# Shifted scores ten heads behind the maxima, and query groups finished among the first maxima and later

### Which function is being tuned?

```python
qh = (q @ Wq.T + bq).reshape(B, S, H, Hd).transpose(0, 2, 1, 3)
kh = (k @ Wk.T + bk).reshape(B, S, H, Hd).transpose(0, 2, 1, 3)
vh = (v @ Wv.T + bv).reshape(B, S, H, Hd).transpose(0, 2, 1, 3)
scores = jnp.einsum('bhqd,bhkd->bhqk', qh, kh) / jnp.sqrt(jnp.float32(Hd))
attn = jax.nn.softmax(scores, axis=-1)
out = jnp.einsum('bhqk,bhkd->bhqd', attn, vh)
return out.transpose(0, 2, 1, 3).reshape(B, S, D) @ Wo.T + bo
```

### What was edited?

In attentions 1 and 3 the lag goes from 14 to 10 heads. Of the first half's query groups the fourth is projected after the second head's maxima; VectorE finishes only the first group before the loop and the others after heads 1, 5 and 7. The layer norm of the second half is turned after the third head and its low part is made after head 9. The second half's groups are projected at p = 12, 16, 20 and 24 into bank 7 and finished two heads later. The filling matmuls at p = 2 and 3 are gone, the maxima are turned one step earlier but behind the shifted scores, and the outputs are turned at heads 5 and 9 of a sequence. Attention 2 keeps its order.

```diff
-        LAG = 14
+        LAG = 10
-        Q_AT = (4, 5, 8, 9)
+        Q_AT = (12, 16, 20, 24)
...  TensorE
                     if hf == 1:
-                        pe.wait_ge(A["qe"], pre["qe"] + a + 3)
+                        pe.wait_ge(A["qe"], pre["qe"] + (a + 3 if L == 2 else a + 4))
...
-                for a in range(HGRP):
+                for a in range(HGRP if L == 2 else HGRP - 1):
                     project_queries(0, a, 2 + a)
-                layer_norm(2 * L, (1,))
+                if L == 2:
+                    layer_norm(4, (1,))
...  weigh_values, turn_outputs
-                            pe.wait_ge(A["qe"], pre["qe"] + adds["qe"])
+                            pe.wait_ge(A["qe"], pre["qe"] + HGRP)
...
+                    elif pair == 0:
+                        pe.wait_ge(A["qe"], pre["qe"] + adds["qe"])
...
                     for p in range(NU + LAG):
-                        if p in (2, 3):
-                            keep_busy(6, 2)
                         if p < NU:
                             max_scores(p)
+                        if p == 1:
+                            project_queries(0, HGRP - 1, 2 + HGRP - 1)
+                        if p == 2:
+                            layer_norm(2 * L, (1,))
                         if p in Q_AT:
-                            project_queries(1, Q_AT.index(p), 4 + Q_AT.index(p) % 2)
-                        if p % 4 == 2 and 0 <= (p - 6) // 4 < 4 * B:
-                            turn_max((p - 6) // 4)
+                            project_queries(1, Q_AT.index(p), 7)
                         w = p - LAG
                         if w >= 0:
                             shifted_scores(w)
                             if w >= 5 and w % 4 == 1:
                                 weigh_values(*divmod((w - 5) // 4, 4))
-                            if w >= H and w % H in (6, 7, 12, 13):
-                                turn_outputs(w // H - 1, w % H // 12, w % 6 % 2)
+                            if w >= H and w % H in (5, 9):
+                                for pair in range(2):
+                                    turn_outputs(w // H - 1, w % H // 9, pair)
+                        if p % 4 == 1 and 0 <= (p - 5) // 4 < 4 * B:
+                            turn_max((p - 5) // 4)
...  ScalarE
-                    for a in range(HGRP):
-                        take_queries(1, a, 4 + a % 2)
-                        if a % 2 == 1:
-                            copy_max(a // 2)
+                    copy_max(0)
                     for w in range(NU):
-                        if w % 4 == 0 and (w + 8) // 4 < 4 * B:
-                            copy_max((w + 8) // 4)
+                        if w % 4 == 0 and (w + 4) // 4 < 4 * B:
+                            copy_max((w + 4) // 4)
+                        if w + LAG in Q_AT:
+                            take_queries(1, Q_AT.index(w + LAG), 7)
...  VectorE
-                for a in range(HGRP):
+                for a in range(HGRP if L == 2 else 1):
                     finish_queries(0, a, 2 + a)
-                ln_turned(2 * L, (1,))
+                if L == 2:
+                    ln_turned(4, (1,))
...
-                    if v in (5, 6, 9, 10):
-                        a = (5, 6, 9, 10).index(v)
-                        finish_queries(1, a, 4 + a % 2)
-                    if v >= LAG + H and (v - LAG) % H in (8, 14):
-                        normalise((v - LAG) // H - 1, (v - LAG) % H // 14)
+                    if v in (1, 5, 7):
+                        a = 1 + (1, 5, 7).index(v)
+                        finish_queries(0, a, 2 + a)
+                    if v == 9:
+                        ln_turned(2 * L, (1,))
+                    if v - 2 in Q_AT:
+                        finish_queries(1, Q_AT.index(v - 2), 7)
+                    if v >= LAG + H and (v - LAG) % H in (7, 11):
+                        normalise((v - LAG) // H - 1, (v - LAG) % H // 11)
```

### What does the profiler show before the change?

How to read it: one execution, slowest core, us unless ns; L and a number is a source line. 1 busy time by engine, 2 the same in 40 slices (tenths; PEclk the granted TensorE clock), 3 DMA queues, 4 the chain that set the end, 5 groups by cost and what they waited for, 6 DMA issues and landing times.

```text
span 664.5 us, 11727 instructions
## 1 busy us (share of the span) xinstructions
PE 597.9 (90%) x3413; PEld 437.8 (66%) x3437; DVE 503.4 (76%) x1287; ACT 362.7 (55%) x639; POOL 225.1 (34%) x438
## 2 busy tenths in 40 slices
PE   8898699977999878998999799999996999987996
PEld 5684588746776556874666557888764777654784
DVE  6857779979776357987753579999969788545896
ACT  6326345524666614553566157888833665632885
POOL 4211255422101113532112027898730000111793
PEclk9989989999999979999999899999999999997999
DMA  8224886210000005711001127777310000000771
GB/s 286 63 95 145 180 196 174 75 49 1 5 27 3 26 1 130 183 32 33 5 5 41 33 78 249 238 234 242 107 33 1 3 28 3 3 0 9 251 244 45
DMA packets 33134, 59.06 MB, mean 89 GB/s; under 512 B 6530, under 2 KB 22562, under 8 KB 33084
## 3 DMA queue, kind: packets, MB, share of 16 engines
q1 hardware_dynamic: 32508, 57.43, 29.4%
q10 hardware_dynamic: 576, 1.02, 0.4%
HBM read 53.61 MB, written 4.29 MB: 87 GB/s over the span
## 4 chain that ended last, share of the span: by engine, by line
PE 66%; DVE 17%; ACT 5%; issue 5%; SPq 3%; DMA 3%; POOL 1%; DVEq 0%; ACTq 0%
PE PS L734 11%; PE PS L735 10%; PE PS L736 10%; PE PS L982 5%; PE PS L890 4%; PE PS L965 4%; PE PS L572 3%; DVE negmax L1684 2%; DVE consts L1690 2%; PE PS L997 2%; DVE qst L1644 2%; DVE hid_lo L1590 1%; PE PS L962 1%; PE PS L938 1%; DVE PS L1584 1%
## 5 line engine op out<-in xcount | busy, mean ns | idle before, releaser
L475 POOL TENSOR_TENSOR wpair<-ring,ones_col 128x128 fp32r<-128x128 f32 (+1 forms) x150 | 88.5, 590 | 148.1 <-PE PS L736 123.3
L1268 ACT ACTIVATE pT<-PS 128x512 f32<-128x512 f32 x160 | 92.3, 593 | 50.8 <-PE PS L965 41.5
L1590 DVE TENSOR_TENSOR hid_lo<-PS,hid_hi 128x512 fp32r<-128x512 f32 x150 | 102.3, 682 | 1.8 <-ACT hid_hi L1176 1.3
L1176 ACT ACTIVATE hid_hi<-PS 128x512 fp32r<-128x512 f32 x150 | 89.2, 594 | 18.6 <-DVE PS L1584 18.1
L477 POOL TENSOR_TENSOR wpair<-ring,wpair 128x128 fp32r<-128x128 f32 (+1 forms) x150 | 88.1, 587 | 11.7
L734 PE MATMUL PS<-xhi,wpair 128*128 128x512 f32 x204 | 85.6, 420 | 6.3 <-POOL wpair L477 5.2
L735 PE MATMUL PS<-xlo,wpair 128*128 128x512 f32 x204 | 82.9, 406 | 0.0
L736 PE MATMUL PS<-xhi,wpair 128*128 128x512 f32 x204 | 82.5, 404 | 0.0
L1170 ACT ACTIVATE pT<-PS,ring 128x512 f32<-128x512 f32 x96 | 66.0, 690 | 18.4 <-PE PS L736 17.3
L890 PE MATMUL PS<-kz,qst 128*128 128x256 f32 x256 | 59.7, 317 | 11.5 <-DVE negmax L1690 7.1
L734 PE MATMUL PS<-hid_hi,wpair 128*128 128x512 f32 x150 | 62.5, 417 | 6.7 <-DVE hid_lo L1590 6.5
(11 more groups left out here) (239 smaller groups left out, 1117.1 us busy)
## 6 DMA issues: line engine op xcount, KB each, us to landing
qst<-gates SPq DMA_DIRECT2D x42, 512.0 KB, 4.8
qst<-gates SPq DMA_DIRECT2D x42, 256.0 KB, 4.2
ring<-in_mlp SPq DMA_DIRECT2D x48, 128.5 KB, 3.1
ring<-in_glu SPq DMA_DIRECT2D x27, 192.0 KB, 4.4
kz<-keys SPq DMA_DIRECT2D x36, 96.0 KB
keys<-qst SPq DMA_DIRECT2D x6, 512.0 KB, 3.7
qst<-kfull SPq DMA_DIRECT2D x96, 4.0 KB
wq<-in_wq SPq DMA_DIRECT2D x3, 256.0 KB, 3.5
```

What stands on the lines that cost most here:

```text
L475: pool.tensor_tensor(wpair[:, pair, 0, c], w, ones, ALU.mult).then_inc(M["wstep"], 1)
L1176: act.activation(hid_hi[:, kept, :], PS[:, gate_bank(glu, kept), :], ACT.Copy).then_inc(M["hi"], 1)
L1268: act.activation(pT[:, w % 8, :], PS[:, 2 + w % 2, :], ACT.Exp, scale=sc).then_inc(A["p"], 1)
L1590: dve.tensor_tensor(hid_lo[:, kept, :], PS[:, gate_bank(glu, kept), :], hid_hi[:, kept, :].bitcast(f32), ALU.subtract).then_inc(M["lo"], 1)
```

### What were the times without the change?

| what | value |
| --- | --- |
| median of three runs | 665.51 us |
| profiled execution, its own time / its span | 666.34 us / 664.5 us |
| busy over the span: PE, DVE, ACT | 597.9 (90%), 503.4 (76%), 362.7 us (55%) |
| mean granted TensorE clock | 0.966 |
| PE busy, 156 to 160 / 160 to 164 us | 3.48 / 3.31 of 4 us |
| DVE busy, 156 to 160 / 160 to 164 us | 3.52 / 4.00 of 4 us |
| PE and DVE busy, 190 to 200 us | 9.65 and 7.04 of 10 us |
| PE and DVE busy, 540 to 550 us | 9.95 and 8.65 of 10 us |
| PE and DVE busy, 510 to 514 us | 1.66 and 3.97 of 4 us |
| granted clock, 164 to 168 / 514 to 518 us | 0.66 / 0.65 |
| projection of one query group (starts 156.09, 156.33, 156.56, 156.80; next matmul 157.03) | 0.94 us |
| one head's maxima on DVE, attention 1 / 3 | 0.69 / 2 x 0.48 us, 0.40 apart |

### What happened to the run time?

The edit saved 1.1% of the run time.

The kernel after takes 657.34 us (median of four runs, 655.75 to 659.42) beside 665.69 us before: ratio 0.9887, 95% interval 0.9863 to 0.9911, which is 5.9 to 9.1 us. The prediction had 662.5 us with 659.0 at the low end, so the kernel came out faster than the whole range.

A forecast was written before the change was run, and what follows sets the result against it. The prediction took VectorE to bound each opening before the shifted scores, and TensorE to be busy almost throughout afterwards. Gains of 1.7 and 2.8 us made 4.5, less 1.5 taken off; it forecast 662.5 us, range 659.0 to 666.5.

The forecast's parts named there:

- the opening: Before the shifted scores, VectorE starts about 2.5 us earlier; first shifted score 5.4 us earlier in attention 1, 7.1 in attention 3.
- The direction: Whole kernel: faster 0.60, same 0.24, slower 0.16.
- its clock time of 160.5 us: Attention 1's first shifted score, after nine maxima and three finishes, forecast at 160.5 instead of 165.9 us.
- The projections' price: Second half's four projections, moved into a loop that TensorE fills, cost 4 x 0.93 = 3.7 us in each attention.
- 0.6 + 3.7 = 4.3 us: Attention 3 gives back 0.6 for the longer masked loop (4.6 against 4.0) and 3.7 for four projections.
- 1.5 us taken off without a row: Loop deduction of 1.5 us for finishes meeting the maxima and maxima reaching queries by DMA only four heads after their copy.
- the sum was 4.5 us: Both attentions before the deduction: attention 1 gains 5.4 - 3.7 = 1.7, attention 3 gains 7.1 - 0.6 - 3.7 = 2.8 us.
- The strongest way to the other side: In the loop each projection costs TensorE time and 0.75 us on VectorE in succession, 6 us more: 667; slower had 0.16.

### Why was the prediction too cautious?

**The main cause.** The smaller lag carries most of the gain. With the lag alone changed from 14 to 10 heads the kernel took 658.26 us, ratio 0.9889, beside 0.9887 for the whole change; with everything but the lag changed it took 664.09 us, ratio 0.9992, and 663.03 us, 0.9949, when filling matmuls kept TensorE's clock up. A group of four heads in the opening keeps VectorE busy while TensorE waits for it, and a group in the end keeps TensorE and ScalarE busy while VectorE waits; in the loop the two kinds of work share the time. With the lag alone changed, attention 1 lost 3.53 us from the opening and 2.98 us from the end and paid 3.39 us in the loop; attention 3 lost 5.14 and 3.25 us and paid 4.63 us. That is 3.1 and 3.8 us. A part of it is the clock: the kernel before ran 3.4 us of each attention at half clock, this kernel none. With only the turning and dividing moved in the kernel before, attention 1 had no half clock either and was 0.8 us shorter, so my estimate is up to 1.5 of the 6.9 us. The Trainium skill, in "Perfetto Trace Analysis", section Optimization Strategy, says that where the most contended engine changes over the kernel, performance may be improved by interleaving those regimes; these numbers agree.

**The direction was right, the opening nearly.** The prediction priced the opening by VectorE's instructions and expected the first shifted score 5.4 us earlier in attention 1 and 7.1 us earlier in attention 3. Counted from the first query matmul it came 6.65 us (18.25 to 11.60) and 7.25 us earlier. In attention 1 the prediction's own terms, nine maxima at 0.67 us and three finishes at 0.75 us, add up to 8.3 us, and 8.25 us were measured from the first maximum; its clock time of 160.5 us had 1.1 us more in it.

**The projections' price was right.** The prediction charged 0.93 us of TensorE for each of the four projections moved into the loop, 7.4 us for both attentions. Groups, four heads from one weighing of the values to the next, are 1.10 us longer with a projection in attention 1 (4.66 against 3.56) and 0.93 us in attention 3 (5.16 against 4.23), and from the first to the last shifted score the two attentions are 7.9 us longer. VectorE starts 2.7 us earlier in each, and the first shifted score comes 4.5 and 3.6 us earlier. With the queries' order put back the two attentions took 163.86 us against 163.58, so this part of the change moves nothing as it was built. In attention 1 the stretch from the first to the last shifted score grew by 4.40 us where 3.7 was forecast, which takes back part of what the opening gained.

**The step that failed: the moved turning and dividing had no term.** From the first to the last shifted score the prediction had attention 3 grow by 0.6 + 3.7 = 4.3 us. It grew by 2.48 us (71.50 to 73.98). With the places of turning and dividing put back in the kernel after it grew by 4.34 us (to 75.84), close to the predicted number, and the kernel took 660.26 us, ratio 0.9932. The old places put 1.2 us of division on VectorE in the middle of a group, where the next maxima wait for it and TensorE for them, twice in attention 3, in groups of 5.55 us; the new places put it just ahead of the weighing, and these groups took 4.65 us. The chain of the kernel before has groups of 4.62, 4.66, 4.75 and 5.55 us there. The prediction priced a group at 4.6 us, which is what the short ones take, and had nothing for the long one. The timing bears this out on the kernel after, where the old places cost about 3 us; on the kernel before, the new places alone gained 0.6 us by the time (ratio 0.9991, 0.9972 to 1.0010), though attention 3 was 1.5 us shorter in the trace.

**The second step that failed: 1.5 us taken off without a row.** It stood for finishes that meet the maxima in the loop and for maxima that reach the queries by DMA only four heads after their copy. No wait for a DMA is among the longest in the loops of the kernel after; in attention 3 the shifted scores (L963, L966) waited for ScalarE alone, issue time aside. From the waits of that kernel, 503 to 578 us: engine, line, releaser, us in total, times, longest.

```profile
ACT pT L1273 <- PE PS L966: 21.5, 22, 1.7
DVE consts L1696 <- PE PS L891: 7.2, 8, 1.5
...
PEld PS L963 <- ACT pT L1273: 1.7, 4, 0.4
```

Without the deduction the sum was 4.5 us, and with the 1.9 us of attention 3's division 6.4 us; the two attentions measured 7.0 us. The other 0.6 us is attention 1, whose opening gained 1.25 us more than forecast and whose loop and end cost 0.7 us more.

**The strongest way to the other side** was that each projection moved into the loop would cost the 0.75 us of its finish on VectorE on top of TensorE's time. A finish is 0.74 us and the groups grew by 1.10 and 0.93 us, so it hides almost wholly.

**What the dropped filling matmuls cost.** Put back, the old order of queries moved nothing, but it was measured without the filling matmuls that it had in the kernel before. With lag 10, the old order and no filling, the openings were 10.13 and 11.47 us; with lag 10, the old order and the filling of before they were 8.70 and 9.96 us. The traces show where the 1.4 and 1.5 us come from. Without the filling TensorE ran two projections at half clock, at 1.71 us and not 0.93 (the first from 154.78 to 156.49 us), and VectorE waited for the scores behind them. Its sixth head's maxima in attention 1, without the filling and with it:

```profile
157.12 0.69 DVE L1685 TENSOR_REDUCE negmax<-PS 128x2 f32<-128x512 f32 x1 [1.41 <-PE PS L890]
156.31 0.69 DVE L1684 TENSOR_REDUCE negmax<-PS 128x2 f32<-128x512 f32 x1 [0.48 <-PE PS L890]
```

They start 5.02 and 3.80 us behind the first maximum. So lag 10 and the new places of dividing, with the old order of queries and its filling, should be about 2 us faster than the kernel after. This is an estimate for the two attentions: 163.86 less the 2.9 us of the openings, or 163.71 (the lag alone changed) less the 1.9 us of the division, against 163.58 us. That kernel was not run.

**What stays open.** The timed difference is 8.35 us and the attentions hold 7.0 us of it, which lies inside the interval (5.9 to 9.1). Between the two profiled executions 3.4 us more (10.4 less 7.0) are in parts whose code is the same: 1.5 us ahead of attention 1, 0.6 us between the attentions and 1.3 us behind attention 3. Ahead of attention 1 the kernel before ran 17.1 us at half clock and the kernel after 13.7, and near 600 us 6.8 and 3.4 us, so most of it goes with the clock; that the change causes this is not shown. The change's parts do not add up simply either: in the traces the lag is worth 6.9 us on the kernel before, some of it clock, 5.9 us beside the other edits, and 4.4 us against the kernel with lag 14 whose clock was kept up. Turning the maxima one step earlier was never changed by itself.

### What carries over to other kernels?

In a loop in which one kind of work runs some steps (the lag) behind another, price a change of the lag as one group less in the opening plus one less in the end, minus one more in the loop, each by its own pace and with everything that leaves the opening with it. Read the loop group by group and not as an average: one group in four that is 0.9 us longer shows a piece of work at the wrong place, when its engine is idle at another moment of the same group. When an edit moves idle time of TensorE or drops the matmuls that fill it, read the granted clock of that stretch as well.

### What did the runs show of the hardware?

The filling matmuls that the change drops, and the order of work in the opening, decide whether TensorE's clock falls there. With lag 14, the new order of queries and no filling it was at 0.50, which is 1.2 GHz, for 6.8 and 10.2 us; with eighteen filling matmuls in each it stayed at 1.00 and the two openings were 0.65 and 0.78 us shorter, although VectorE sets most of their pace. At half clock a projection of four matmuls took 1.71 us and not 0.93, long enough for VectorE to wait for it. With lag 10 and the filling matmuls of before it stayed at 1.00 as well; with lag 14 and the same filling it fell late in each opening, at 165.3 and 513.4 us, for 3.4 us. The Trainium skill, in "TensorE: Matmul & The Clock Gate", section What's actually happening, says that the throttled state is the default and that activity releases it; the traces agree, since each fall in the attentions came in an opening, where TensorE waited for VectorE.
